# Pair order, background schedule and stage boundaries of an eight-core attention and ternary FFN kernel

**Profiler page.** One profiled execution on the slowest core, in us unless ns is written; L12 is line 12 of the kernel. 1 busy time (PEld: TensorE's weight loads), 2 busy tenths in 40 slices (PEclk: granted clock), 3 DMA queues, 4 the chain that ended last, 5 costly groups with the idle time before them and its releaser, 6 DMA issues.

```text
span 3592.6 us, 49423 instructions; the slowest of 8 cores (3540.2 to 3592.6 us)
## 1 busy us (share of the span) xinstructions
PE 3224.6 (90%) x15618; PEld 1518.0 (42%) x15618; DVE 1948.5 (54%) x3493; ACT 1537.0 (43%) x2764; POOL 616.7 (17%) x819
## 2 busy tenths in 40 slices
PE   5999999979989999999898999899853998988999
PEld 2444444434444444444444444444420443433444
DVE  3643444457777777777676777777654222222000
ACT  3432233336766776666666767666650000000000
POOL 1111111112222222222222222222210101101100
PEclk9999999989999999999999999999975999999999
DMA  9999789866877777767777787767557778667553
GB/s 228 282 221 294 253 260 290 248 148 139 159 140 152 146 158 161 146 128 150 156 147 139 153 160 145 140 154 154 106 99 231 237 269 245 247 220 253 219 189 139
DMA packets 835725, 673.92 MB, mean 188 GB/s; under 512 B 684048, under 2 KB 741520, under 8 KB 815888
## 3 DMA queue, kind: packets, MB, share of 16 engines
q1 hardware_dynamic: 809760, 587.38, 64.2%
q0 software_dynamic: 25712, 83.38, 11.4%
HBM read 447.82 MB, written 71.30 MB: 144 GB/s over the span
## 4 chain that ended last, share of the span: by engine, by line
PE 46%; DMA 23%; DVE 12%; issue 9%; ACT 5%; SPq 3%; POOL 1%; DVEq 0%; ACTq 0%; POOLq 0%
PE psum L1044 12%; DMA wst<-wpr 9%; PE psum L1181 7%; PE psum L1116 7%; PE psum L1126 7%; PE psum L1095 6%; DMA ksw<-ke 4%; DMA pt_big<-p_big 3%; PE psum L1186 3%; DMA fca<-wfc 3%; DVE negm L797 3%; PE psum L1143 2%; ACT psum L1007 2%; PE psum L1065 2%; SPq L468 2%
## 5 line engine op out<-in xcount | busy, mean ns | idle before, releaser
L1095 PE MATMUL psum<-krot,qrot 128*128 128x512 bf16 x2048 | 625.5, 388 | 72.2 <-ACT p_sml L1007 51.6
L1181 PE MATMUL psum<-qpr,h_c 128*128 128x512 bf16 x2560 | 583.5, 387 | 99.9 <-DMA h_c<-hT_scr 56.4
L1126 PE MATMUL psum<-xown,qfc 128*128 128x512 bf16 x2560 | 649.7, 381 | 15.9 <-DVE o_sb L902 12.3
L797 DVE TENSOR_REDUCE negm<-psum 128x1 f32<-128x1024 f32 x384 | 468.8, 1222 | 320.1 <-PE psum L1095 313.0
L1007 ACT ACTIVATE p_big<-psum,negm 128x1024 bf16<-128x1024 f32 x320 | 356.4, 1114 | 346.3 <-DVE negm L797 271.3
L1181 PEld LDWEIGHTS psum<-qpr,h_c 128*128 128x128 bf16 x2560 | 251.1, 99 | 422.8 <-issue 132.7
L1007 ACT ACTIVATE psum<-psum,mfin 128x1024 f32<-128x1024 f32 x384 | 416.5, 1085 | 6.5 <-PE psum L1095 5.0
L1126 PEld LDWEIGHTS psum<-xown,qfc 128*128 128x128 bf16 x2560 | 249.6, 98 | 329.3 <-issue 37.5
L1095 PEld LDWEIGHTS psum<-krot,qrot 128*128 128x128 bf16 x2048 | 191.2, 99 | 283.2 <-issue 128.1
L1143 PE MATMUL psum<-pt_big,v_hd 128*128 128x256 bf16 (+1 forms) x1664 | 219.1, 279 | 59.3 <-DMA pt_big<-p_big 55.8
L878 DVE TENSOR_SCALAR qpr<-wst,thr 128x1024 bf16<-128x1024 f32 x80 | 60.6, 757 | 384.4 <-DMA wst<-wpr 384.4
(11 more groups left out here) (101 smaller groups left out, 3525.1 us busy)
## 6 DMA issues: line engine op xcount, KB each, us to landing
h_c<-hT_scr SPq DMA_DIRECT2D x32, 2560.0 KB, 12.7
fca<-wfc SPq DMA_DIRECT2D x80, 512.0 KB, 6.1
pra<-wpr SPq DMA_DIRECT2D x80, 512.0 KB, 6.6
fcst<-wfc SPq DMA_DIRECT2D x40, 1024.0 KB, 6.1
wst<-wpr SPq DMA_DIRECT2D x80, 512.0 KB, 7.6
x_t<-xp SPq DMA_DIRECT2D x32, 1024.0 KB, 6.4
o_c<-o_scr SPq DMA_DIRECT2D x32, 1024.0 KB, 14.6
ksw<-ke POOLq DMA_DIRECT2D x192, 128.0 KB, 5.6
```

The lines of the kernel that those rows point to most:

```text
L797: v.tensor_reduce(negm[:, j, vv, t:t+1], src, axis=ax, op=ALU.max, negate=True).then_inc(sem["smax"], 1)
L1095: ins = t_.matmul(psum[:, c0+b2*512:c0+(b2+1)*512], qrot[h % 2][:, i*128:(i+1)*128], krot[h % 2][:, :, b*256:(b+1)*256], start=True, stop= ...
L1126: ins = t_.matmul(psum[:, bank:bank+512], qfc[fb % 2][:, cb*128:(cb+1)*128], xown[:, cb, tc*512:(tc+1)*512], start=(cb == 0), stop=(cb == ...
L1181: t_.matmul(psum[:, bank:bank+512], h_c[z % 2][:, fb, c0:c0+128], qpr[q % 2][:, fs, :], start=(fb == 0), stop=False)
```

**Starting point.**

| what | value |
|---|---|
| median of 3 runs (range) | 3767.17 us (3604.68 to 4008.91) |
| time of the profiled execution | 3594.16 us |
| its span, slowest core | 3592.6 us |
| busy: PE, DVE, ACT, POOL | 90%, 54%, 43%, 17% |
| moved by DMA | 673.92 MB, mean 188 GB/s |
| spans of the 8 cores | 3540.2 to 3592.6 us |
| mean granted clock of the 8 cores | 0.962 to 0.972 |

**Reference program.**

```python
# x: [4, 4096, 2048]; 16 heads of 128; w_fc: [5120, 2048]; w_proj: [2048, 5120]
xn = _layernorm(x, axis=-1)
# attention
q, k, v = xn @ Wq + bq, xn @ Wk + bk, xn @ Wv + bv      # split into 16 heads
q, k = apply_rope(q), apply_rope(k)
attn = softmax(einsum('bhqd,bhkd->bhqk', q, k) * scale)  # over all keys
attn = attn * tril                                       # causal mask after the softmax
a = einsum('bhqk,bhkd->bhqd', attn, v).reshape(...) @ Wo + bo
# FFN with weights in {-m, 0, m}; m = mean(abs(w)), threshold 0.7 m
h = square(relu(einsum('bsd,hd->bsh', xn, ternarize_weight(w_fc))))
f = einsum('bsh,dh->bsd', h, ternarize_weight(w_proj))
return x + a + f
```

**Modification.** A head's pairs go in the order 0 7 1 6 2 5 3 4. Its projections move into windows 0, 2 and 4, and the hidden-layer groups are dealt anew over heads. The half swaps of the rotation are issued by ScalarE's queue instead of GpSimd's, the rotation follows one slot later, and VectorE evacuates ahead of the row maxima of a slot. In the first stage the issue of the small constants moves behind eight tiles, the second quarter of `wv` waits for the third `x` tile, the first eight value groups go by quarter, `wk` has three buffers instead of two, and ScalarE evacuates a key group ahead of its |w| sum. The sum over partitions, the thresholds and the root become part of the windows of head 0 (group T, in window 1). Scores begin after 8 of 36 rotations. In the last stage the first quarter of groups 0 to 7 runs block by block over eight banks (`down_blocks`), its first blocks in the last two windows; weight strips are loaded by SyncE, hidden and attention tiles by ScalarE, and `x`, `wo` and the output by GpSimd.

```diff
...
 
-ORDER = (7, 0, 6, 1, 5, 2, 4, 3)
...
 def head_groups(h):
 
     if h < NH - 1:
-        proj = ((0, 1), (2,), (3,), (4,), (5,), (6,), (7,), ())
-        ffn = (1, 1, 1, 2, 1, 2 if h % 2 else 1, 1, 2)
+        proj = ((0, 1, 2), (), (3, 4, 5), (), (6, 7), (), (), ())
+        ffn = (0, 2, 0, 2, 0, 2, 2, 2 if h % 5 == 4 else 1)
         if h == 0:
-            ffn = (0, 0, 1, 2, 2, 2, 1, 2)
+            ffn = (0, 0, 0, 2, 1, 2, 2, 2)
     else:
         proj = ((),) * 8
-        ffn = (2, 2, 2, 2, 2, 2, 2, 2)
+        ffn = (2, 2, 3, 2, 3, 2, 2, 2)
     return proj, ffn
...
         h, k = wdw // 8, wdw % 8
-        groups = []
+        groups = [("T", 0, 1.0)] if wdw == 1 else []
...
+        a = max(free, started[fb] - 12)
+        assert a + 3 <= started[fb], (fb, a, started[fb])
...
+def strips_by(cg):
+
+    return 20 + max(0, cg - 7)*5//2 if cg < 16 else min(80, 40 + (cg - 15)*5//4)
...
             sy.dma_start(out=x_t[1][:], in_=d["xp"][128:256, :]).then_inc(sem["x1"], 16)
+            sy.dma_start(out=x_t[2][:], in_=d["xp"][256:384, :]).then_inc(sem["x2"], 16)
             sy.dma_start(out=bvq[:], in_=d["bvb"][:, 0:1024]).then_inc(sem["bv"], 16)
-            sy.dma_start(out=bqc[:], in_=d["bqc"]).then_inc(sem["const"], 16)
-            sy.dma_start(out=bkc[:], in_=d["bkc"]).then_inc(sem["const"], 16)
-            sy.dma_start(out=mk2[:].rearrange("p s k -> p (s k)"), in_=d["mk2"]).then_inc(sem["const"], 16)
-            sy.dma_start(out=x_t[2][:], in_=d["xp"][256:384, :]).then_inc(sem["x2"], 16)
             for t in range(NTB):
+                if t == 8:
+                    sy.dma_start(out=bqc[:], in_=d["bqc"]).then_inc(sem["const"], 16)
+                    sy.dma_start(out=bkc[:], in_=d["bkc"]).then_inc(sem["const"], 16)
+                    sy.dma_start(out=mk2[:].rearrange("p s k -> p (s k)"),
+                                 in_=d["mk2"]).then_inc(sem["const"], 16)
...
+                if e == 100:
+                    load_head(sy, 0)
+            for r in range(NROPE - 3, NROPE):
+                store_k(sy, r)
...
                     sy.dma_start(out=hT_scr[2*tc:2*tc+2, :, fb, :].rearrange("c p n -> p c n"),
                                  in_=h_t[f % 4][:].rearrange("p (c n) -> p c n", c=2)
                                  ).then_inc(sem[f"hst{f % 4}"], 16)
+                if slot == NTILE:
+                    load_wpr(sy, 0)
+                    load_wpr(sy, 1)
+                    load_hq(sy, 0)
+                    load_hq(sy, 1)
+                if slot == NTILE + 9:
+                    load_wpr(sy, 2)
+                    load_wpr(sy, 3)
+                    load_hq(sy, 2)
                 for u in o_store.get(slot, ()):
                     sy.wait_ge(sem["oev"], u + 1)
...
+        def load_hq(e, c):
+
+            for b in range(2):
+                e.wait_ge(sem[f"hst{b}"], 16*(4*c + 4))
+            if c == 0:
+                e.wait_ge(sem["brope"], 4*(NH - 1))
+            elif c == 2:
+                e.wait_ge(sem["st"], NTILE)
+            elif c >= 3:
+                e.wait_ge(sem["hqd"], c - 2)
+            for tc in range(4):
+                ins = e.dma_start(out=h_q[c % 3][:, tc, :, :], in_=hT_scr[tc, :, 4*c:4*c+4, :])
+                ins.then_inc(sem[f"hq{c % 3}"], 16)
...
+            for i in range(4, 80):
...
             load_wv(g, 0)
+            g.wait_ge(sem["x2"], 16)
             load_wv(g, 1)
...
+            g.wait_ge(sem["vev"], 128)
+            g.dma_start(out=wk_t[2][:], in_=d["wk"][2]).then_inc(sem["wk2"], 16)
             for r in range(NROPE):
+
+                h = {4: 3, 6: 4}.get(r, r//2)
+                if r in (4, 6) or (r >= 10 and r % 2 == 0 and h < NH):
+                    g.wait_ge(sem["kqg"], 2*r)
+                    g.dma_start(out=wk_t[h % 3][:], in_=d["wk"][h]).then_inc(sem[f"wk{h % 3}"], 16)
+                if r == 16:
+                    g.wait_ge(sem["kqg"], 16)
+                    g.dma_start(out=wq_t[:], in_=d["wq"][1]).then_inc(sem["wq_b"], 16)
...
             for slot in range(8*NWIN + 8):
+                if slot == NTILE - 32:
+                    load_wo(g, 0)
                 for m in proj.get(slot, ()):
                     hn, gi = m // 8 + 1, m % 8
-                    if gi % 2 == 1:
-                        rb = m // 2
-                        b = rb % 2
-                        g.wait_ge(sem["pev"], m + 1)
-                        g.dma_start(out=ksw[b][0:64, :],
-                                    in_=ke[b][64:128, :]).then_inc(sem[f"bsw{b}"], 16)
-                        g.dma_start(out=ksw[b][64:128, :],
-                                    in_=ke[b][0:64, :]).then_inc(sem[f"bsw{b}"], 16)
                     if gi == 3 and hn + 1 < NH:
+                        g.wait_ge(sem["pg"], m + 1)
                         g.dma_start(out=wq_t[:], in_=d["wq"][hn + 1]).then_inc(sem["wq_b"], 16)
...
         def load_wo(g, q):
             if q == 0:
-                g.wait_ge(sem["av"], NPAIR - 1)
+                g.wait_ge(sem["st"], 64*(NH - 1))
+                g.wait_ge(sem["pg"], 8*(NH - 1))
             elif q == 1:
-                g.wait_ge(sem["st"], NTILE)
-                g.wait_ge(sem["pg"], 8*(NH - 1))
-                g.wait_ge(sem["brope"], 4*(NH - 1))
+                g.wait_ge(sem["fg"], 4*NFB)
+                g.wait_ge(sem["hqd"], NFB//4)
+                g.wait_ge(sem["ptern"], 20)
...
+            v.wait_ge(sem["kqg"], NKQ)
+            v.memset(ones[:], 1.0).then_inc(sem["ones"], 1)
             v.wait_ge(sem["prs"], 80)
...
-                v.wait_ge(sem["tr01"], 16*(NPAIR//2))
-            if i == 12:
-                v.wait_ge(sem["tr10"], 16*(NPAIR//2))
-                v.wait_ge(sem["tr11"], 16*(NPAIR//2))
+            b = wbuf(i)
+            v.wait_ge(sem[f"w{b}"], wcount(i))
+            if i == 0:
+                v.wait_ge(sem["av"], 8*(NH - 1))
+            if i == 4 or i == 8:
+                for vv in range(2):
+                    v.wait_ge(sem[f"tr{i//4 - 1}{vv}"], 16*(NPAIR//2))
             if i == 16:
                 v.wait_ge(sem["av"], NPAIR)
+            if i == 20:
+                v.wait_ge(sem["hqd"], NFB//4)
+                for n in range(4):
+                    v.wait_ge(sem[f"hst{n}"], 16*NFB)
...
-                if slot < NTILE:
-                    h, j, vv, t, u = tile_of(slot)
-                    if t <= j // 2:
-                        row_max(v, slot)
+                if slot == 4:
+                    abs_sums(v)
+                if slot == FINISH["T", 0] + 1:
+                    thresholds(v)
+                if slot == FINISH["T", 0] + 3:
+                    root_step(v)
                 for m in proj.get(slot, ()):
                     proj_evac(v, m)
...
+                if slot in (NTILE + 6, NTILE + 7, NTILE + 11, NTILE + 13):
+                    tern_proj(v, (NTILE + 6, NTILE + 7, NTILE + 11, NTILE + 13).index(slot))
+                if slot < NTILE:
+                    h, j, vv, t, u = tile_of(slot)
+                    if t <= j // 2:
+                        row_max(v, slot)
...
         def vector_third(v):
-            for i in range(20):
+            for i in range(4, 20):
                 tern_proj(v, i)
...
-                while nxt < 80 and nxt < 20 + (cg + 1)*3//2 and nxt // 20 <= cg // 16 + 1:
+                while nxt < strips_by(cg):
                     tern_proj(v, nxt)
...
         def scalar_first(s):
-            s.wait_ge(sem["const"], 48)
-            s.wait_ge(sem["bqs"], 1)
-            s.activation(bqs[:], bqc[:], AF.Identity, scale=SCALE).then_inc(sem["bqs"], 1)
+            s.wait_ge(sem["eps"], 1)
...
-            s.wait_ge(sem["bqs"], 2)
+            s.wait_ge(sem["const"], 48)
+            s.activation(bqs[:], bqc[:], AF.Identity, scale=SCALE).then_inc(sem["bqs"], 1)
+            s.wait_ge(sem["bqs"], 1)
             for e in range(64 + NKQ):
                 k = e*2//3
+                if e >= 64:
+                    kq_evac(s, e - 64)
...
+        def half_swap(s, m):
+
+            b = (m // 2) % 2
+            s.wait_ge(sem["pev"], m + 1)
+            if m >= 4:
+                s.wait_ge(sem["brope"], m//2 - 1)
+            s.dma_start(out=ksw[b][0:64, :], in_=ke[b][64:128, :]).then_inc(sem[f"bsw{b}"], 16)
+            s.dma_start(out=ksw[b][64:128, :], in_=ke[b][0:64, :]).then_inc(sem[f"bsw{b}"], 16)
...
+            swap = at_slot("P", 2)
             for slot in range(8*NWIN + 8):
+                if slot == FINISH["T", 0] + 2:
+                    root_of_mean(s)
+                for m in swap.get(slot, ()):
+                    if m % 2 == 1:
+                        half_swap(s, m)
...
+        def scalar_third(s):
+            load_hq(s, 3)
+            for c in range(4, 10):
+                load_hq(s, c)
+                if c == 5:
+                    for b in range(2):
+                        s.wait_ge(sem[f"ost{b}"], 16*(NPAIR//2))
+                if c >= 6:
+                    load_oc(s, c - 6)
```

(132 more changed lines are left out.)

180 lines of the change are left out of this document (80 added, 100 removed), and 2 rows, old and new, of the table names.

**Forecast.** TensorE, busy for 90% of 3592.6 us, was taken to bound the kernel, with 368 us idle. Terms of 15, 12, 45, 35 and 75 us sum to 182, giving 3411; allowing for overlap and shortfall, 3445 us, range 3370 to 3640.

**Effect.** New time over old: 0.9735, so faster.

The changed kernel took 3508.13 and 3513.34 us where the kernel before took 3604.68 and 3608.18 us: ratio 0.9735, 95% interval 0.9693 to 0.9777, so 2.7% faster. The profiled execution took 3513.34 us, its slowest core 3511.8 us. In the sessions of the experiments the kernel before took 3573 to 3607 us, so 10 us between two kernels are not much.

A forecast was written before the change was run, and what follows sets the result against it.

The forecast's parts named there:

- The last stage: Last stage: eight banks over a block chunk, early strips and separate queues should take 75 us off.
- The new deal of hidden-layer groups: Heads: 19 groups, 66 us, move from earlier heads to the last head and the windows behind it; net 45 us.
- Pair order, swaps and evacuations: Mid-attention: new order, ScalarE-issued swaps and evacuations ahead of row maxima might take a quarter of TensorE's idle time, some 35 us.
- Moving the constants: Start: small constant loads issued behind eight tiles, so the first normalised tile waits less; 15 us taken.
- the hand-over to attention: Before attention, where TensorE stands still 18 of 65 us: scores no longer wait for all rotations or the threshold; 12 us.
- keep the rest: Last stage: transfers, then needed faster, keep what remains of TensorE's waits beyond the 75 us; no size of its own.
- The rival way to slower: ScalarE's swap waits delay exponentials 3 us in each of 60 pairs, last stage gains nothing; about 3700 us; slower: 0.05.

**Why the prediction was right in direction and wrong in size.**

The forecast was 3445 us from a profiled 3594, 4% less, by a sum of 182 us cut to about 150. The kernel took 3508 to 3513 us, 2.7% less. By the medians of the cores in the traces the stages account for 79 us: 15 to the first score, 39 in heads 1 to 14 and 38 in the last stage, less 9 given back in head 0 and 5 in the last head. The steps that failed are terms of the sum. The last stage was put at 75 us and gave 38. The new deal of hidden-layer groups was put at 45 and gave 17 when made alone. Pair order, swaps and evacuations were put at 35 together, and leave 11 if the deal's 28 us are taken from the 39 of heads 1 to 14. Moving the constants was put at 15, and the key groups of the first stage began 9 us later instead. Only the hand-over to attention came out at least as high as it was put: 12 us forecast, 24 measured, of which head 0 gave 9 back.

**Main cause.** The gain has two halves, and each is idle time of TensorE that was filled: 40 us of it in the last head became 8, and 104 us in the last stage became 65, while heads 1 to 14 have more than before, 156 us where they had 138 (medians of the cores). In attention the causes are the new deal of hidden-layer groups, which fills the last head, and VectorE's evacuations ahead of row maxima: the deal alone, on the kernel before, took 28 us off heads 1 to 14, and putting the maxima first again in the changed kernel cost 22 us there. The pair order with its windows took 21 back (with the old ones the kernel took 3490 to 3494 us), so some 10 of the 39 us of these heads stay without a cause. In the last stage it is, by the traces, the block-by-block start: the pause of 48 us, with TensorE idle for 38 and the rest at half clock, is gone, and the stage went from 904.7 to 866.4 us. In the runs that left its code alone the stage stayed within 3 us of the one number or the other. No run took back this start, or the new queues of its loads, by itself, so their shares are not shown.

**The new pair order: wrong sign.** The forecast had a quarter of mid-attention's idle time, 35 us, from order, swaps and evacuations together, and gave no reason why the order should bring any of it. Idle time in mid-attention rose from 74 to 85 us in 900. The evacuations gave 22 us and hid that the order lost 21. Score matmuls waited 105 us for exponentials against 63 before, and 42 with the old pairs, projection windows and places of the hidden-layer groups put back. Where scores wait most, in two of a head's eight windows, VectorE is idle for only 1.2 to 1.4 us of 14 to 15, busy with evacuations and rotations that the new windows bring in a bunch, and ScalarE waits for its row maxima. That this is the cause is argued from the trace; a run with the projection windows changed alone was not made. It is not the place of the maxima within a slot: with them ahead of the evacuations the scores still waited 100 us. The swaps on ScalarE's queue are what kept the new order from costing far more. With the new order and the swaps on GpSimd the kernel took 3739 us, slower than before the change, since swaps, the load of the next projection weights and the transposes of a big pair then delay one another: ScalarE waited 316 us for these transposes where it waited 106. With the old order and the swaps on GpSimd it took 3464 to 3495 us, no more than with the old order and the swaps on ScalarE, so all that was gained by moving them was to undo what the bunching would have cost. The Trainium skill, in "DMA: Bandwidth & Descriptors", section "Issuing engines are not separate DMA queues", says that DMAs of any issuing engine run on the same 16 DMA engines, and that spreading them saves little but issue time. The old order agrees with this (1599 us in heads 1 to 14 on GpSimd's queue, 1614 on ScalarE's). The new one does not (1841 against 1635), and there the measurement decides.

**Dealing the groups anew: right mechanism, too large.** The forecast counted each group taken from a head as 3.45 us, 62 in heads 1 to 14 and net 45 with the last head. Made alone in the kernel before, in one execution, it gave 28, and net 17, as the last head grew by 11. A head is not bound by TensorE's work only: with less of it the score matmuls waited 96 us for exponentials of small pairs instead of 52.

**The last stage: right mechanism, half the size.** The forecast was 75 us. The stage gave 38, or 52 if the four hidden-layer groups that now run inside it (64 matmuls at 0.216 us, 14 us) are counted. The waits for hidden tiles fell from 56.4 to 15.7 us. But those for ternary strips stayed, 39.7 us in all where they were 43.5: before the second quarter TensorE stands for 36 us in ten pieces, and its granted clock is 0.57 of 2.4 GHz over a stretch of 50 us. The strips of that quarter stand in VectorE's list behind evacuations which wait for x tiles, and those land up to 35 us late behind output weights on GpSimd's queue. Four x buffers gave 11 us, earlier strips alone nothing, both 15. The DMA engines were then 96% busy, and VectorE still waited 23 us in one piece for the store of an output tile, so whether bandwidth or this wait keeps the rest is open. That transfers would "keep the rest" was right in kind; which transfers, and that the order of one list put them in series, was not forecast.

**The start: nothing, then a loss.** The forecast took 15 us for moving the small constants. The first matmul came at 44.1 us instead of 45.2 (medians). The first tile was normalised 21 us sooner, but its transpose then took 24 us to issue, behind the first loads, where it had taken 6; from 5 to 45 us the DMA engines were busy without a break. The first transposes on SyncE's queue, changed kernel and kernel before:

```profile
14.21 24.27 SPq L418 DMA_TRANSPOSE xown<-xn_t  x1
...
39.20 6.12 SPq L418 DMA_TRANSPOSE xown<-xn_t  x1
```

```profile
34.94 6.40 SPq L372 DMA_TRANSPOSE xown<-xn_t  x1
```

The constants were the last to land in the chain, but by this trace it was the mass of loads that took the time. TensorE then ran dry twice more while it computed the values: of its 50.2 us of waits for transposed tiles 43.3 are the first, and 6.9 are new. The keys began 9 us later than before, at 498 us instead of 489.5.

**The hand-over: more than forecast, a third given back.** From the first key group to the first score it takes 250 us instead of 274, where 1152 matmuls need 249 at the rate of a full stretch (1114 in 240.0 us); 24 us came from there, not 12. Head 0 gives 9 of them back: up to 890 us its scores wait 17 us for exponentials where they waited 6, and VectorE's list has the last rotations and the thresholds among the row maxima there.

**The range** of 3370 to 3640 us held the time. In part that was luck, as what the order lost the evacuations made up for, and neither was forecast by itself. The rival way to slower, swaps on ScalarE's queue delaying the exponentials, didn't come: ScalarE's busy time is the same (1537 and 1538 us), with the old order heads 1 to 14 took 1614 us with the swaps on ScalarE and 1599 on GpSimd, which leaves at most 15 us for it, and the danger lay on the other queue. What made the forecast 65 us too low was the sum: its terms make 182 us, the stages 79, and the cut of 34 us for overlap was a third of the difference.

**What to carry to other kernels.**

Even out the whole loop, not the bottleneck's windows alone: before bunching work beside light stretches, count what each piece sets off on the other engines and queues in the slots behind it. Where the order of one list puts an instruction that waits for a late transfer ahead of work that the bottleneck needs, expect a second such wait behind the first: here more buffers gave 11 us, an earlier slot nothing, and both 15. When the chain shows a small transfer as the last to land, ask what else was on the queue; here its removal moved the wait to the next transfer.

**What had not been expected of the hardware.**

Between 900 and 2500 us the swaps of 128 KB landed in 4.0 us (median) from GpSimd's queue and 5.2 from ScalarE's with the projections spread out, and in 10.4 and 5.7 us with them bunched. In the bunched order the load of the next query weights, which is on GpSimd's queue in both, took 18.4 us to land with the swaps on that queue and 6.9 without, and the longest transpose of a big pair 32.0 against 15.5. Each number is from one trace, its slowest core. Why the DMA engines serve this mixture so badly from one queue and well from another stays open.
